# Making the sums of propagation step 1 beside the scatter, all source tiles but the last one

### What does this kernel compute?

```
x: (6250, 128) f32; src, dst: (200000,), sorted by dst, dst = 6250 * u**2 (low nodes get most edges)
h = encoder (two linear layers) of relu(layernorm(x))              # (6250, 128)
for w in conv_w:                                         # 5 propagation steps
    m = h @ w
    agg = segment_sum(m[src], dst)                       # A @ m, A[dst, src] = number of edges
    gi = agg @ wih.T + bih;  gh = h @ whh.T + bhh        # GRU cell, H = 128
    r, z = sigmoid(gi_r + gh_r), sigmoid(gi_z + gh_z)
    n = tanh(gi_n + r * gh_n)
    h = (1 - z) * n + z * h
x = x + sigmoid(decoder(relu(h)))
out = x + relu(hw[-1] + segment_max(hw[rel, src] + bias[rel], dst) + bias[-1])   # relational layer
```

### Which lines change?

The sums of step 1 no longer wait for the end of step 0. When window `j` of counts has been used for step 0 and its gates, the same loaded window is multiplied with the messages of step 1 that exist by then (source tiles 0 to 4j+3, the "column"). Then the four source tiles `4j..4j+3`, which just got their messages, are multiplied with the counts of all earlier windows (a "row pass"), whose blocks of four tiles are loaded again into the buffer. DVE adds the results into `partial`, which lies in the memory of `x1`; `x1` is loaded again from HBM afterwards. Only source tile 48 is left for after step 0: the "rim", two matmuls for a window, added by DVE into `sums`. The waits ahead of the gates are finer than before: on the bank's reader, and no longer on the finished `h`. A window of step 1 then is rim, gates, cell and next messages. Steps 2 to 4 are as before.

```diff
+    TAIL = 4 * FULL_WINDOWS
+    RIM = TILES - TAIL
+    ROW_PASSES = range(1, FULL_WINDOWS)
+    WAVES = 2
...
+        early = []
+        for j in range(WINDOWS):
+            early.append(("column", j, j))
+            if j in ROW_PASSES:
+                early += [("row", w, j) for w in range(j)]
+        early += [("rim", w, None) for w in range(WINDOWS)]
...
+            def rim_load(w):
+                a, width = rim_place(w), wins[w][1]
+                sp.dma_start(counts[:, a:a + RIM, :width], cells[w][:, TAIL:, :width]).then_inc(rim_loaded[w], 16)
...
-                load(0, n, width)
-            for t in range(1, STEPS):
-                with sp.Fori(0, FULL_WINDOWS) as n:
+                for half, (a, b) in enumerate(LOADS):
+                    free(half, ("window", n))
+                    sp.dma_start(counts[:, a:b, :width], cells[n][:, a:b, :width]).then_inc(wave_loaded[half], 16)
+                if n in ROW_PASSES:
+                    for w in range(n):
+                        half, a = row_place(w)
+                        if w in (0, 6):
+                            free(half, ("rows", n))
+                        sp.dma_start(counts[:, a:a + 4, :], cells[w][:, 4 * n:4 * n + 4, :]).then_inc(wave_loaded[half], 16)
+            for half in range(2):
+                sp.wait_ge(*last_read(half, ("window", WINDOWS - 1)))
+                for w in range(WINDOWS):
+                    if w < 9 and (rim_place(w) >= LOADS[0][1]) == bool(half):
+                        rim_load(w)
+            sp.wait_ge(early_done, place["rim", 4, None] + 1)
+            a, b = LOADS[0]
+            sp.dma_start(counts[:, a:b, :], cells[0][:, a:b, :]).then_inc(loaded[0], 16)
+            for w in range(9, WINDOWS):
+                sp.wait_ge(early_done, place["rim", w - 4, None] + 1)
+                rim_load(w)
+            sp.wait_ge(early_done, place["rim", WINDOWS - 1, None] + 1)
+            a, b = LOADS[1]
+            sp.dma_start(counts[:, a:b, :], cells[0][:, a:b, :]).then_inc(loaded[1], 16)
+            sp.wait_ge(sums_copied, WAVES * WINDOWS)
+            sp.dma_start(mem["x1"][:], dram["x"].rearrange("(k p) f -> p k f", p=P)).then_inc(x_in, 16)
+            for t in range(WAVES, STEPS):
+                with sp.Fori(1 if t == WAVES else 0, FULL_WINDOWS) as n:
                     load(t, n, WIN)
                 load(t, FULL_WINDOWS, LAST)
+            sp.wait_ge(x_in, 32)
...
-                if later(t, n):
-                    pe.wait_ge(h_done, g)
                 if t:
                     pe.wait_ge(h_copied, g - (WINDOWS - 1))
                 hw = h[:, at(n, width)]
                 for bank, gate in ((R, 0), (Z, 1)):
+                    if later(t, n):
+                        pe.wait_ge(gates_acted, g * 2 - 1 + gate)
                     mm(psum[:, bank, :width], w("wih", gate), sums[:, :width], start=True, stop=False)
                     mm(psum[:, bank, :width], w("whh", gate), hw, start=False, stop=True)
+                if later(t, n):
+                    pe.wait_ge(cand_pre, g)
                 mm(psum[:, IN, :width], w("wih", 2), sums[:, :width], start=True, stop=True)
                 mm(psum[:, HN, :width], w("whh", 2), hw, start=True, stop=True).then_inc(gates_done, 1)
@@ -935,6 +1030,82 @@
...
+            def accumulate(bank, source, places, width, is_first, is_last):
+                for n, (k, at_) in enumerate(places):
+                    for i in range(2):
+                        last = mm(bank, source[:, k, i, :], counts[:, at_, :width],
+                                  start=(is_first and n == 0 and i == 0), stop=(is_last and n == len(places) - 1 and i == 1))
+                return last
+            def own(lo, hi):
+                return [(k, k) for k in range(lo, hi)]
+            def ring_turn(what):
+                q = place[what] - 2
+                if q >= place["rim", 0, None]:
+                    pe.wait_ge(sums_copied, WINDOWS + early[q][1] + 1)
+                elif q >= 0:
+                    pe.wait_ge(early_step.sem, q + 1)
+            for j, (_, width) in enumerate(wins):
+                if j:
+                    pe.wait_ge(sums_copied, j)
+                else:
+                    pe.wait_ge(low_done, G)
+                for side, (a, b) in enumerate(LOADS):
+                    pe.wait_ge(wave_loaded[side], 16 * loads_through(side, ("window", j)))
+                    last = accumulate(psum[:, SUMS, :width], parts[0], own(a, b), width, side == 0, side == 1)
+                last.then_inc(step0_summed, 1)
+                gates(0, j, width)
+                what = ("column", j, j)
+                ring_turn(what)
+                bank, end = early_bank(what, width), min(4 * j, TAIL)
+                with_own = 4 * j < TAIL
+                cut = LOADS[0][1]
+                if end:
+                    pe.wait_ge(low_done, G + end // 4)
+                    last = accumulate(bank, parts[1], own(0, min(end, cut)), width, True, not with_own and end <= cut)
+                if j in LEAVES_EARLY:
+                    last.then_inc(first_half_left, 1)
+                if end > cut:
+                    last = accumulate(bank, parts[1], own(cut, end), width, False, not with_own)
+                next_m(0, j, width)
+                if with_own:
+                    pe.wait_ge(low_done, G + j + 1)
+                    last = accumulate(bank, parts[1], own(end, end + 4), width, end == 0, True)
+                last.then_inc(early_done, 1)
+                if j in ROW_PASSES:
+                    for v_ in range(j):
+                        side, a = row_place(v_)
+                        what = ("row", v_, j)
+                        ring_turn(what)
+                        if v_ in (0, 6):
+                            pe.wait_ge(wave_loaded[side], 16 * loads_through(side, ("rows", j)))
+                        last = accumulate(early_bank(what, WIN), parts[1], [(4 * j + i, a + i) for i in range(4)], WIN, True, True)
+                        last.then_inc(early_done, 1)
+            def rim(n):
+                what, width = ("rim", n, None), wins[n][1]
+                ring_turn(what)
+                pe.wait_ge(rim_loaded[n], 16)
+                a, bank = rim_place(n), early_bank(what, width)
+                if n == 0:
+                    pe.wait_ge(low_done, 2 * G)
+                last = accumulate(bank, parts[1], [(TAIL + i, a + i) for i in range(RIM)], width, True, True)
+                last.then_inc(early_done, 1)
+            rim(0)
+            for n in range(FULL_WINDOWS):
+                rim(n + 1)
+                gates(1, n, WIN)
+                if n:
+                    next_m(1, n - 1, WIN)
+            next_m(1, FULL_WINDOWS - 1, WIN)
...
+            def rim_sums(n):
+                what, width = ("rim", n, None), wins[n][1]
+                dve.wait_ge(early_done, place[what] + 1)
+                dve.wait_ge(gates_done, WINDOWS + n)
+                if n == 0:
+                    dve.wait_ge(early_step.sem, early_step.value)
+                v.scalar_tensor_tensor(out=sums[:, :width], in0=early_bank(what, width), scalar=unscale[:, 1:2].bitcast(F32),
+                                       in1=partial[:, at(n, width)], op0=ALU.mult, op1=ALU.add).then_inc(sums_copied, 1)
+            def cell(t, n, width, between=lambda: None):
                 g = n + t * WINDOWS
                 hw = h[:, at(n, width)]
                 dve.wait_ge(gates_acted, g * 2 + 2)
@@ -1064,6 +1256,7 @@
                                        in1=gate_r[:, :width], op0=ALU.add, op1=ALU.mult).then_inc(cand_step, 1)
                 dve.wait_ge(cand_step, g * 3 + 1)
                 v.tensor_tensor(diff[:, :width], diff[:, :width], psum[:, IN, :width], ALU.add).then_inc(cand_pre, 1)
+                between()
                 dve.wait_ge(cand_done, g + 1)
...
+            def early_sum(what, width):
+                kind, w_, _ = what
+                to = partial[:, at(w_, width)]
+                dve.wait_ge(early_done, place[what] + 1)
+                if kind == "column":
+                    ins = v.tensor_scalar(to, early_bank(what, width), unscale[:, 1:2].bitcast(F32), None, ALU.mult)
+                else:
+                    dve.wait_ge(early_step.sem, early_step.value)
+                    ins = v.scalar_tensor_tensor(out=to, in0=early_bank(what, width), scalar=unscale[:, 1:2].bitcast(F32),
+                                                 in1=to, op0=ALU.mult, op1=ALU.add)
+                ins.then_inc(*early_step.add())
+            for n, (_, width) in enumerate(wins):
+                cell(0, n, width)
+                low_part(0, n, width)
+                for what in early:
+                    if what[2] == n:
+                        early_sum(what, width)
+            rim_sums(0)
+            for n in range(FULL_WINDOWS):
+                cell(1, n, WIN, between=lambda: rim_sums(n + 1))
+                if n:
```

(78 more changed lines are left out.)

### What does the profiler show before the change?

One profiled execution on the slowest core, in us unless ns is written; L12 is line 12 of the kernel. 1 busy time (PEld: TensorE's weight loads), 2 busy tenths in 40 slices (PEclk: granted clock), 3 DMA queues, 4 the chain that ended last, 5 costly groups with the idle time before them and its releaser, 6 DMA issues. The chain is left out here.

```text
span 6237.3 us, 33128 instructions
## 1 busy us (share of the span) xinstructions
PE 2157.4 (35%) x10027; PEld 1130.6 (18%) x10027; DVE 1846.4 (30%) x3439; ACT 373.6 (6%) x584; POOL 3082.7 (49%) x3202
## 2 busy tenths in 40 slices
PE   0113532310222133599999999850000000000000
PEld 0113521100111011244444444420000000000000
DVE  9998953000000000011111111343222222222222
ACT  0100001000000000011111111220000000000000
POOL 0005777777777777200000000027777777777776
PEclk9655556555666566799999999985555555555555
DMA  9300000110211122577767777333333333333333
GB/s 427 143 10 28 0 0 21 42 42 23 61 41 41 41 83 83 152 230 219 244 214 242 235 223 241 130 145 106 98 106 106 99 105 105 99 105 106 99 106 90
DMA packets 544552, 730.83 MB, mean 117 GB/s; under 512 B 112405, under 2 KB 494998, under 8 KB 529254
## 3 DMA queue, kind: packets, MB, share of 16 engines
q1 hardware_dynamic: 440486, 539.39, 26.1%
q0 software_dynamic: 101984, 106.70, 7.3%
q10 hardware_dynamic: 2016, 84.02, 3.1%
HBM read 512.69 MB, written 217.20 MB: 117 GB/s over the span
## 5 line engine op out<-in xcount | busy, mean ns | idle before, releaser
L1313 POOL DMA_INDIRECT gathered<-scratch_table,table_index x1568 | 1490.3, 950 | 2096.9 <-ACTq L1276 1595.6
L118 POOL DMA_INDIRECT scratch_counts<-cells x1568 | 1527.6, 974 | 509.5 <-issue 505.8
L895 PE MATMUL banks<-counts_window,m_parts 128*128 128x512 f16 (+1 forms) x6370 | 1348.1, 372 | 1123.7 <-DMA counts_window<-scratch_counts 1109.8
L1349 DVE SCALAR_TENSOR_TENSOR best<-best,cap_slots,gathered 128x128 f32<-128x128 f32 x1568 | 554.7, 354 | 1391.1 <-DMA gathered<-scratch_table,table_index 1338.9
L895 PEld LDWEIGHTS banks<-counts_window,m_parts 128*128 128x128 f16 x6370 | 606.0, 99 | 1862.1 <-DMA counts_window<-scratch_counts 893.5
L1063 DVE SCALAR_TENSOR_TENSOR difference<-banks,packed,gate_r 128x512 f32<-128x512 f32 (+1 forms) x65 | 46.8, 720 | 2198.2 <-ACT gate_z L979 2198.2
L1377 PE MATMUL banks<-identity,all_through_spread 128*128 128x128 f32 x1 | 0.5, 476 | 2005.3 <-DVE all_through_spread L1360 2005.3
L1377 PEld LDWEIGHTS banks<-identity,all_through_spread 128*128 128x128 f32 x1 | 0.2, 183 | 2005.4 <-DVE all_through_spread L1360 2005.4
L724 PE MATMUL banks<-one_hot_low,one_hot_high 128*64 128x128 bf16 x1536 | 183.8, 314 | 135.8 <-DVE one_hot_high L652 135.8
L479 POOL IOTA spare_cells<- 128x2048 int32 x1 | 1.8, 1835 | 452.8 <-POOLq L129 452.8
L650 DVE TENSOR_TENSOR one_hot_low<-banks,dst_low 128x2048 bf16<-128x2048 f32 x98 | 223.2, 2277 | 0.0
(11 more groups left out here) (228 smaller groups left out, 1726.6 us busy)
## 6 DMA issues: line engine op xcount, KB each, us to landing
counts_window<-scratch_counts SPq DMA_DIRECT2D x60, 3200.0 KB, 12.0
counts_window<-scratch_counts SPq DMA_DIRECT2D x60, 3072.0 KB
scratch_maxima<-best SPq DMA_DIRECT2D x98, 1024.0 KB, 4.0
scratch_counts<-zeros ACTq DMA_DIRECT2D x13, 6272.0 KB, 99.6
scratch_counts<-cells POOLq DMA_INDIRECT x1568
scratch_table<-table_rows SPq DMA_DIRECT2D x49, 512.0 KB, 2.6
gathered<-scratch_table,table_index POOLq DMA_INDIRECT x1568, 2.5
counts_window<-scratch_counts SPq DMA_DIRECT2D x5, 800.0 KB, 5.6
```

What stands on the lines that cost most here:

```text
L118: nc.gpsimd.indirect_dma_start(out=dram["counts"], out_offset=bass.IndirectOffsetOnAxis(ap=indices[:, s, j:j + 1], axis=0), in_=counts[:, ...
L895: last = mm(psum[:, SUMS, :width], parts[t % 2][:, k, i, :], counts[:, k, :width], start=(k == 0 and i == 0), stop=(k == TILES - 1 and i = ...
L1313: nc.gpsimd.indirect_dma_start(out=rows[:, slot, j, :], out_offset=None, in_=dram["table"], in_offset=bass.IndirectOffsetOnAxis(ap=mem["ta ...
L1349: v.scalar_tensor_tensor(out=best[:, slot, j, :], in0=before, scalar=cap_slots[:, slot, j:j + 1], in1=rows[:, slot, j, :], op0=ALU.min, op ...
```

### What were the times without the change?

| what | value |
|---|---|
| median of 3 runs | 6238.89 us (6235.39 to 6238.94) |
| profiled execution | 6239.06 us, span 6237.3 us |
| scatter on GpSimd, L118, 1568 indirect DMAs | first starts at 517.5 us, last at 2553.6 us, median 958 ns each |
| sums of a window copied, L971, 65 times | first at 1154.1 us, last at 3971.9 us |
| TensorE busy, 1800 to 2200 us (scatter) | 90.17 us of 400, granted clock 0.60 |
| TensorE busy, 2900 to 3900 us (steps 1 to 4) | 97 to 99% of each 200 us, granted clock 0.98 to 1.00 |
| matmuls of the counts, L895 | 6370, 1348.1 us busy |

### What happened to the run time?

The edit saved 2.5% of the run time.

The changed kernel takes 6081.79 us (median of 4 runs, 6078.97 to 6084.11), the kernel before beside it 6238.62 us: a ratio of 0.975, 95% interval 0.9733 to 0.9766, 156.8 us less. The forecast was 6088 us, 150 us less.

The account below looks back on a forecast made before the run. GpSimd was taken to pace the scatter, TensorE every step behind it. Step 1 starting at about 2660 us, twelve windows of 126 us and 10 us for the end gave a 150 us gain: 6088 us, range 6050 to 6130.

Parts of the forecast that it names:

- The sum: Whole kernel: step 1 starts at about 2660 us instead of 2606, step 2 at about 2797 instead of 2948.6; gain 150 us.
- The later stages: The stages after step 1: claimed not to change.
- The scatter was to be hardly delayed: GpSimd paces the scatter at 1.27 us a transfer; added DVE and DMA work was expected hardly to delay it.
- The work behind the arrival of window 11: Before step 1: gates 5 us, column 11 21 us, row pass 11 19 us, window 12 about 20 us.
- the row of window 11: Profile row of window 11's second half, 48 matmuls from 2575.0 to 2587.6 us; best pace taken as about 0.22 us each.
- a serial chain of 9 us: Each window of step 1: gates 5.4 us, two sigmoids and two DVE operations 2.8 us, rim's DVE operation about 0.8 us.
- a slow clock of 1.5 us: Each window of step 1: 1.5 us added, as eight small matmuls after idle time took 1.44 us against about 1.05.
- 10 us for the end: End of step 1: 10 us added after twelve windows of 126 us, before step 2 starts at about 2797 us.
- The feared side: Half clock: backlog about 100 us before step 1, chain 15 us a window, scatter 45 us slower; about 6255 us, slower 0.03.

### Why was the prediction right?

**The main cause.** Step 1 was bound by TensorE's count matmuls, 98 for a window, and the change does all but two of them ahead of the step, most of them while GpSimd's scatter still paces the kernel. Step 1 became 210.1 us shorter (342.5 to 132.4 us) and started 53.9 us later, which makes 156.2 us of the 156.8 measured. With each window's two remaining matmuls repeated 49 times, and no load put back, step 1 took 342.1 us again (342.5 us in the kernel before), and the kernel ran 53 us slower than before. The change also lets the gates of a window start earlier, by finer waits; these alone, in the kernel before, gave a ratio of 1.0001.

**The sum.** It holds in its total and nearly in its terms:

| term | forecast | measured |
|---|---|---|
| start of step 1, 2606.1 us before | about 2660 us | 2660.05 us |
| step 1, 342.5 us before | 137 us (2660 to 2797) | 132.4 us (2660.05 to 2792.46) |
| start of step 2, 2948.6 us before | about 2797 us | 2792.46 us, 156.2 us earlier |
| whole kernel | 150 us less | 156.8 us less |

The later stages give nothing back: the last sums of step 4 are copied at 3814.99 us instead of 3971.86, 156.9 us earlier.

**The scatter was to be hardly delayed.** Its last transfer starts at 2558.6 us instead of 2553.6. The forecast's sum had no term for these 5 us. Without any row pass (the products of each new group of messages with all earlier windows) the last transfer started at 2553.9 us, so the row passes, with their loads and DVE's additions, are what delays it; which of these does was not tried.

**The work behind the arrival of window 11 was to cost 54 us.** It costs 53.9. The last row pass is 18.8 us of that, as the run without it showed, near the 19 us that were forecast for 88 matmuls at 0.22 us. The other ten passes are hidden but for the 4 to 5 us of the scatter. (The forecast ascribed its 0.22 us to the row of window 11, whose 48 matmuls took 12.56 us, 0.26 each; it is the pace of the rows at the starts of steps 1 and 2 before, 11.13 and 10.96 us for 50. Column 11 did run at it: 88 matmuls in 19.16 us.) That the total fits so closely is luck. The second half of window 11 came 5.7 us later than the forecast assumed (2580.7 us, not 2575.0). From there to the end of the last row pass it took about 61 us, as forecast (the end, 2641.7 us, is an estimate: 96 matmuls of 0.216 us from 2620.99 us). Window 12 then took about 18.4 us instead of 20, and the forecast's own terms led to 2656 us, which it rounded up to 2660. The Trainium skill, page "TensorE: Matmul & The Clock Gate", section "Wait — 56ns, not 53.3ns?", gives 215.7 ns from one matmul of 512 columns to the next at 2.4 GHz; the trace agrees: in the run with the remaining matmuls repeated 49 times, 98 of them take 21.15 us (2710.45 to 2731.60), 215.8 ns each.

**A window of step 1 was to be a serial chain of 9 us and a slow clock of 1.5 us.** The chain is 8.94 us, in the windows whose gates run at the full clock: gates, two sigmoids, two DVE operations, the addition that makes the next sums. With the old wait for the finished `h` put back, which delays the next gates by another 2.3 us, a window took 13.7 us and the kernel about 33 us more, so there is no slack in the chain. The clock costs 1.4 us in the mean (10.31 against 8.94 us from the first sigmoid of a window to that of the next): nine of eleven windows take 10.50 to 10.64 us and two 8.94. TensorE's idle time in a window was put at some 3.5 us and is 2.20, as the next messages and the two remaining count matmuls fill the rest. With repeated matmuls in TensorE's gap, which cut the idle time from 2.20 to 0.47 us, all windows but the last took 8.94 us and step 1 was 10.6 us shorter. The Trainium skill tells of a like case on the same page, section "A second HAM failure mode: psum-queue depth-cycling" (HAM is its name for what sets the clock): a bf16 kernel in which TensorE idles briefly between groups of matmuls, so often that its clock goes to and fro between the two levels. The trace agrees, with a granted clock of 0.88 in the chain, and of 0.98 with the gaps filled.

**What missed, by little.** The chain was put at 126 us for twelve windows (10.5 each) plus 10 us for the end. Measured are 113.4 us for eleven windows of 10.31 us, 6.9 us from the start of the step to the first sigmoid, and 12.1 us from the last sigmoid of a full window to step 2; in those 12.1 us TensorE waits 6.87 us, for the cell of window 11 to give the next messages. Eleven windows of 10.5 us would be 115.5 us, 2.1 too many; the twelfth window and the end, 20.5 us, stood for 6.9 + 12.1 = 19.0 us. With 1 us of rounding (136 us of terms, 137 in the forecast), these are the 4.6 us by which step 1 was overestimated (137 against 132.4).

**The feared side** was a backlog: early work at half clock outgrowing the time between two windows. It did not come up, as the clock was higher beside the added work: the granted clock between 2400 and 2500 us is 0.90 (0.74 before, with TensorE busy for 78.28 us of the 100 and 42.30 before), 88 column matmuls and 80 row matmuls of window 10 run at 0.22 us each, and TensorE still waits 10.66 us for window 11.

### What carries over to other kernels?

Work that fills an engine in one stage can be moved beside a stage that another engine paces; what it then costs is mostly what depends on the last piece to arrive, here 53.9 us, of which 5 come from a later end of the scatter, and what it leaves behind is the latency chain that it had covered. Price both from rows before moving anything: 342.5 us of matmuls became 53.9 us of late work and a chain of 132.4 us. Coarse waits cost nothing while the engine is full (ratio 1.0001 without them), and 33 us once the step is a chain.

### What did the runs show of the hardware that was not expected?

**TensorE's clock fell again and again with gaps of only 2.2 us.** With idle times of 2.20 to 3.10 us ahead of the gates, the gates of nine windows of eleven ran in part at the lower of the two levels (two matmuls in up to 2.07 us instead of 1.02 to 1.12); after the same 2.20 us two windows stayed at full clock. After gaps of 0.47 us none fell. Eight more matmuls in each window, which only repeat what is there and fill the gap, shortened the window by 1.4 us in the mean.

**The load of counts at the end of the scatter has a long tail.** The load of window 11 is issued at 2540.8 us and its second half is used at 2580.7 us. The share of the 16 DMA engines and the GB/s that they moved, in 40 slices of 1.75 us from 2530 to 2600 us in the changed kernel:

```profile
DMA  3000001989999999979991222210000000000000
GB/s 111 0 0 0 0 0 41 336 277 375 351 344 351 350 346 351 190 45 60 52 57 18 32 25 25 36 18 2 0 5 0 0 0 0 0 0 0 0 0 0
```

Most of the 6.3 MB has moved after some 18 us, by 2560 us; then, for about 17 us more, the engines move only 18 to 60 GB/s, and TensorE waits 14.20 us for the rest. The kernel before has such a wait too, 9.04 us. The load of window 10, of the same size and wholly beside the scatter, has no such tail: in the changed kernel it moves at up to 372 GB/s and is over after about 20 us (2460 to 2480 us). So it is not enough that scatter transfers run beside a load. The tail begins when the last scatter transfer has been issued (2558.6 us); it is there too without any row pass, where that transfer starts at 2553.9 us. Its cause stays open, and it lies on the path of both kernels.
